# The decay-weighted q products (MT) made on VectorE instead of GpSimd, in an attention and expert kernel

**Profiler page.** One profiled execution on the slowest core, in us unless ns is written; L12 is line 12 of the kernel. 1 busy time (PEld: TensorE's weight loads), 2 busy tenths in 40 slices (PEclk: granted clock), 3 DMA queues, 4 the chain that ended last, 5 costly groups with the idle time before them and its releaser, 6 DMA issues.

```text
span 3361.7 us, 56634 instructions
## 1 busy us (share of the span) xinstructions
PE 2980.8 (89%) x18444; PEld 2450.7 (73%) x18444; DVE 3021.0 (90%) x9165; ACT 1792.1 (53%) x4175; POOL 2365.7 (70%) x2522
## 2 busy tenths in 40 slices
PE   7843899999999999999999999999999999999997
PEld 4421777777777777777877777777877787777876
DVE  4997899999999999999999999999899999999996
ACT  3321555555555555556555555556555555555554
POOL 0004777787777877777777877777777877777774
PEclk9976999999999999999999999999999999999999
DMA  1002455545555455545545455545545455544552
GB/s 61 1 1 80 133 149 134 138 134 146 149 135 138 131 149 142 138 129 140 153 132 136 133 147 142 140 124 140 152 132 137 134 146 144 138 128 136 155 137 81
DMA packets 541829, 428.00 MB, mean 127 GB/s; under 512 B 247008, under 2 KB 450784, under 8 KB 541536
## 3 DMA queue, kind: packets, MB, share of 16 engines
q1 hardware_dynamic: 476000, 222.98, 24.4%
q0 software_dynamic: 65536, 201.39, 22.3%
HBM read 345.61 MB, written 45.09 MB: 116 GB/s over the span
## 4 chain that ended last, share of the span: by engine, by line
DVE 42%; PE 37%; ACT 12%; issue 6%; POOL 1%; another core or an unknown queue 1%; DMA 1%; POOLq 1%; SPq 0%; DVEq 0%; ACTq 0%
DVE mix L1228 11%; PE ps L584 7%; DVE qkv L1187 6%; PE ps L526 5%; PE ps L569 4%; PE ps L522 4%; PE ps L505 4%; DVE outer L1240 4%; DVE xr L1244 3%; PE ps L576 3%; PE ps L556 3%; ACT L824 2%; ACT L841 2%; PE ps L539 2%; DVE rows L1207 2%
## 5 line engine op out<-in xcount | busy, mean ns | idle before, releaser
L958 POOL DMA_INDIRECT rows<-table,idx_all x1024 | 1231.0, 1202 | 370.7 <-issue 282.4
L813 ACT ACTIVATE qkv<-qkv 128x512 f32<-128x512 f32 x256 | 160.9, 629 | 579.8 <-DVE qkv L1187 452.0
L556 PEld LDWEIGHTS ps<-X,AT 128*128 128x128 f32 x3072 | 367.5, 192 | 62.5 <-issue 42.9
L556 PE MATMUL ps<-X,AT 128*128 128x128 f32 x3072 | 385.8, 277 | 23.5 <-issue 15.4
L576 PE MATMUL ps<-XT,E 128*128 128x128 f32 x3072 | 400.4, 277 | 0.0
L1228 DVE SCALAR_TENSOR_TENSOR mix<-rows,zc,mix 128x256 f32<-128x256 f32 x896 | 391.9, 504 | 7.4 <-ACT zc L824 7.4
L576 PEld LDWEIGHTS ps<-XT,E 128*128 128x128 f32 x3072 | 368.7, 192 | 0.0
L946 POOL COPY gn<-gates 128x8 f32<-128x8 f32 x64 | 12.4, 194 | 505.7 <-SPq L330 268.2
L942 POOL TENSOR_SCALAR xg<-xg,rms 128x128 f32<-128x128 f32 x520 | 357.1, 702 | 7.0
L950 POOL TENSOR_SCALAR gm<-cst,gn 128x128 f32<-128x128 f32 x512 | 341.3, 683 | 6.4
L1175 DVE TENSOR_TENSOR E<-ps,cst 128x512 f32<-128x512 f32 x384 | 256.7, 688 | 74.2 <-PE ps L556 70.0
(11 more groups left out here) (165 smaller groups left out, 6470.2 us busy)
## 6 DMA issues: line engine op xcount, KB each, us to landing
Wvz<-wvz SPq DMA_DIRECT2D x64, 512.0 KB, 3.2
xb<-xnT SPq DMA_DIRECT2D x64, 512.0 KB
whole<-AT SPq DMA_DIRECT2D x128, 256.0 KB
X<-whole SPq DMA_DIRECT2D x128, 256.0 KB, 4.3
XT<-whole SPq DMA_DIRECT2D x128, 256.0 KB, 4.7
wo<-woh SPq DMA_DIRECT2D x65, 256.0 KB
Wkq<-wkq SPq DMA_DIRECT2D x64, 256.0 KB, 2.9
rows<-table,idx_all POOLq DMA_INDIRECT x1024
```

The source lines that it names most:

```text
L556: done = mm(ps[:, g, (a % 4) * P:(a % 4 + 1) * P], AT_b[:, a, :], src[:, a, :], start=True, stop=True)
L958: pool.indirect_dma_start(rows[:, m, :], None, table[:, :], bass.IndirectOffsetOnAxis(ap=idx_all[:, f // 4, c:c + 1], axis=0)).then_inc(ga ...
```

**Old kernel.**

- time, median of 3 runs: 3351.63 us (3351.44 to 3358.79)
- the profiled execution: its time, its span: 3363.52 us, 3361.7 us
- mean granted clock of TensorE: 0.958
- TensorE (PE) busy: 2980.8 us (89%)
- VectorE (DVE) busy: 3021.0 us (90%)
- ScalarE (ACT) busy: 1792.1 us (53%)
- GpSimd (POOL) busy: 2365.7 us (70%)
- chain that ended last: DVE 42%, PE 37%, ACT 12%, issue 6%
- GpSimd making MT (L987): 163.9 us, 128 times, 1304 ns each

**Task.**

```python
q, k, v = silu(conv4(x @ w_qkvz))             # per head, width 128
beta, g = sigmoid(b), -exp(A_log) * softplus(a + dt_bias)
q, k = l2norm(q) * DK ** (-0.5), l2norm(k)
def step(state, inp):
    state = state * exp(g_t)
    delta = (v_t - einsum('bhkv,bhk->bhv', state, k_t)) * b_t
    state = state + einsum('bhk,bhv->bhkv', k_t, delta)
    o = einsum('bhkv,bhk->bhv', state, q_t)
y = rmsnorm(out * silu(z)) * norm_w           # then @ w_out
# the expert layer, for the rows picked by top_k
z = act(einsum('btd,bthkd->bthk', h, down_embed[indices]) * softmax(sc))
out = einsum('bthk,bthkd->btd', z, up_embed[indices])
```

**Patch.** The two operations that make MT leave GpSimd's program and go into VectorE's, as `output_weights`, between the masking of kq and the second expert mix. The semaphore that reports MT is now counted by VectorE; VectorE's own wait for it goes away, TensorE and ScalarE wait for the renamed one. GpSimd goes from norm straight to the wait ahead of the second gathers.

```diff
@@ TensorE and ScalarE @@
-                        pe.wait_ge(sm["mt_p"], last("mt_p"))
+                        pe.wait_ge(sm["mt_v"], last("mt_v"))
...
-                    act.wait_ge(sm["mt_p"], last("mt_p"))
+                    act.wait_ge(sm["mt_v"], last("mt_v"))
@@ GpSimd, one_pass @@
                 pool.wait_ge(sm["ssk_v"], at("ssk_v", 2))
                 pool.tensor_tensor(norm2[nx][:, :], ss[:, :, :].rearrange("p w t -> p (w t)"), both, ALU.pow).then_inc(sm["norm_p"], 1)
-                pool.wait_ge(sm["exp_done"], at("exp_done", 2))
-                pool.wait_ge(sm["kq_v"], at("kq_v", 1))
-                for g in range(2):
-                    pool.tensor_tensor(MT2[nx][:, 4 * g:4 * g + 4, :].rearrange("p (t r) i -> p t r i", r=R),
-                                       kq[:, 2 * g:2 * g + 2, :].unsqueeze(2).broadcast_to([P, 2, R, P]),
-                                       DT[:, 4 * g:4 * g + 4, :].rearrange("p (t r) i -> p t r i", r=R), ALU.mult).then_inc(sm["mt_p"], 1)
                 if n is not None:
                     pool.wait_ge(sm["mix_v"], at("mix_v", 1))
                 gather(f, 1)
@@ VectorE, one_pass @@
+                def output_weights():
+
+                    dve.wait_ge(sm["kq_v"], at("kq_v", 1))
+                    for g in range(2):
+                        V.tensor_tensor(MT2[nx][:, 4 * g:4 * g + 4, :].rearrange("p (t r) i -> p t r i", r=R),
+                                        kq[:, 2 * g:2 * g + 2, :].unsqueeze(2).broadcast_to([P, 2, R, P]),
+                                        DT[:, 4 * g:4 * g + 4, :].rearrange("p (t r) i -> p t r i", r=R), ALU.mult).then_inc(sm["mt_v"], 1)
...
                         dve.wait_ge(sm["norm_p"], last("norm_p"))
-                        dve.wait_ge(sm["mt_p"], last("mt_p"))
...
                 if front:
                     causal_part()
+                    output_weights()
                 if back:
                     expert_mix(1)
```

More of the change, by code:

```diff
@@ L145, in program @@
                  "km_v kq_v ssk_v s_v at_v e_v conv_v ys0_v r1_v ys1_v xg_v acc_v rms_v elim_v dot_v "
-                 "gn_p gm_p cols_p norm_p mt_p rms_p y_p zero_p scal_step silu_e sim_v mix_v "
+                 "gn_p gm_p cols_p norm_p mt_v rms_p y_p zero_p scal_step silu_e sim_v mix_v "
                  "h2_s gate_v gate_s half_v o1_v invt_out invt_in").split()
@@ L172, in program @@
                    s_v=1, at_v=2, rms_v=1, mix_v=1, elim_v=1, ys0_v=2, ys1_v=2, r1_v=4, acc_v=2, cols_p=1, zero_p=1,
-                   gn_p=1, gm_p=8, rms_p=1, y_p=8, norm_p=1, half_v=1, o1_v=1, mt_p=2, w_vz=32, xb_in=16, wo_in=16, w_kq=32,
+                   gn_p=1, gm_p=8, rms_p=1, y_p=8, norm_p=1, half_v=1, o1_v=1, mt_v=2, w_vz=32, xb_in=16, wo_in=16, w_kq=32,
                    blocks_out=32, blocks_in=16, inv_out=16, inv_in=32, invt_out=16, invt_in=32)
```

**Estimate beforehand.** The stretch was taken to hang on VectorE, whose scaled Y TensorE awaits: 1.35 us added, 1.95 removed, 0.6 us a pass gained, 38 us over 64 passes, or 3313 us. Predicted 3315 us, between 3285 and 3350.

**After the run.** New time over old: 0.9771, so faster.

| | before | after |
|---|---|---|
| time, median of 8 runs | 3351.88 us (3348.14 to 3358.79) | 3275.46 us (3268.53 to 3285.12) |
| span of the profiled execution | 3361.7 us | 3274.6 us |
| mean granted clock of TensorE | 0.958 | 0.971 |
| VectorE busy | 3021.0 us | 2958.3 us |
| GpSimd busy | 2365.7 us | 2176.3 us |

The ratio is 0.9771, with a 95% interval of 0.9757 to 0.9786: the kernel is 2.3% faster, about 77 us. VectorE took over 128 operations and is nevertheless busy for 63 us less.

The account below looks back on a forecast made before the run.

Parts of the forecast that it names:

- the hold: On VectorE while GpSimd makes MT: an add, small outer products and subtractions run long, losing 1.6 to 2.0 us a pass.
- the term for what the change removes: VectorE's loss beside GpSimd's two MT operations, said to go with the change: 1.95 us a pass off the chain.
- where TensorE's own products set the pass: Caveat on the 0.6 us a pass net gain: part may be lost at TensorE's products; no size given.
- The price: Two added 128x512 operations on VectorE, both inputs in SBUF: 1.3 to 1.4 us a pass, 1.35 in the sum.
- The way to slower: GpSimd's scaling of xg or power holds VectorE's new operations: 86 us cost, 3438 us; slower given 0.12.
- Off the chain: GpSimd's own time, 2.69 us a pass less; second gathers start up to 2.7 us sooner, which no wait asks for.

**Why the prediction had the direction and not the size.**

**The main cause.** GpSimd's two products with both inputs in SBUF held VectorE's operations with two inputs in SBUF, in the stretch where TensorE waits for VectorE. With MT set to zero by memsets, so with these products on neither engine and TensorE's work unchanged, the kernel took 0.9532 of the time before, 157 us less (148 to 166). Making them on VectorE costs 80 of those 157 us, and 77 are left: 3351.88 to 3275.46 us.

**What was right.** The prediction read the hold from VectorE's own rows: small outer products with a mean of 597 ns that take 0.18 us alone. After the change they take 175. The size of the hold was nearly right also: 1.95 us a pass was forecast, and the rows that shortened give 128.6 us, 2.0 a pass, with the mixes some 135 us, 2.1 a pass. With two-input products of constants put on GpSimd in the kernel after, the holds came back on whatever VectorE had there, and the time rose to 3444.4 us in a single run. With memsets as long as the products on GpSimd nothing was held. The Trainium skill says this in "SBUF — State Buffer", section "Who interferes with whom": a VectorE instruction with two SBUF inputs contends with a GpSimd instruction that reads SBUF, and not with one that only writes. The runs agree for the products and the memsets: 1.49 us for the add beside the former, 0.42 beside the latter. They do not for GpSimd's power of 128x8, which reads SBUF too: beside it the add kept its 0.42 us, and the measurement decides.

**The step that failed.** It was the term for what the change removes: 1.95 us a pass, 125 us in all, measured 157. The sum took VectorE's held time as the whole of it and put at nothing what the wait does to TensorE's clock; it expected that, if anything, a part would be lost "where TensorE's own products set the pass". It was the other way about. TensorE did not only wait for the held VectorE. In 31 of 64 passes its clock stood at its lower level (0.50) right after the idle time; in one of them eight 128x256 products took 3.04 us there and the next eight, at the full clock, 1.89. VectorE then waited for products of TensorE, 32 us in all, of which 5 are left after the change. With five unused products on TensorE in that wait, MT still on GpSimd and as much of VectorE held as before, the lower level vanished there, VectorE's waits fell to the same 5 us, and 20 us were gone (12 to 28), of which 8 may come of VectorE's reaching that place 0.13 us a pass sooner. Held operations (129 us), faster mixes (392 us of busy time before, 385 with MT left out, some 7) and the clock (12 to 20) make 148 to 156 of the 157 us. That these three add up is a sum over different runs, not a measurement of its own. Nor did the change keep all of the clock's part: after it, 15 passes have a fall at another place, where before had 8.

**The price.** Forecast 1.35 us a pass, 86 us; the runs give 80. In the trace the first of the second mixes starts only about 1.1 us later in its pass; before, VectorE had stood 0.11 us in the mean ahead of it waiting for ScalarE, and that wait is filled.

**How the net came out double.** The forecast of 38 us was a difference, 125 less 86. The first term was a fifth too small, the second 7% too large. Such errors in two large terms made a net gain of 77 us, twice the forecast, and 3275.46 us lies outside the range of 3285 to 3350.

**The way to slower.** It was that GpSimd's scaling of xg or its power would hold the new products on VectorE. The products take 689 ns, as long as their like elsewhere (693), so they were not held. It was GpSimd that paid: its scaling of xg went from 702 to 782 ns in the mean, 1.06 us for the 121 that ran beside the products and 0.70 for the others, and the time went down all the same.

**Off the chain.** The second gathers, which after the change start 1.5 us sooner behind the masking of kq, were said to be worth nothing. With MT left out, a GpSimd that was busy 153 or 64 us in that place gave 3190.1 and 3190.98 us, so that holds. One thing stays open. Three longer memsets on GpSimd in the kernel after cost 29 us: in 32 passes a report of TensorE reached VectorE up to 2.16 us late, with VectorE held nowhere and no fall of the clock at that wait. Its cause was not found. In the traces before and after the change no pass but the last waits as long there, so it is no part of the gain.

**What to carry to other kernels.**

Look for small VectorE operations with a mean far over their shortest time, and see what GpSimd runs beside them: an operation of two SBUF inputs on GpSimd can cost VectorE most of its own length (here some 1.05 us for 1.30), so moving it to VectorE, which did it here in 0.69 us, may be worth it though VectorE is the fuller engine. Price both terms on their own, then add what the waiting engine loses after its idle time: read the granted clock right behind the waits that will shrink. Where the forecast is a small difference of two large terms, the range has to be that of the terms.

**What was not expected of the hardware.**

- A power of 128x8 on GpSimd held nothing. In the kernel after it ran for 1.66 us beside the last mixes and the add, and the add took its 0.42 us. The products of 128x512 held one operation each until about their own end: two of 2.50 us together beside operations of 1.28 and 1.19 us.
- The clock after an idle wait: the lower level followed the wait of about 2.1 us in the mean in 31 of 64 passes, and none of 64 when the wait was 0.90 us, or 0.80 with the unused products. A longer wait did not bring it more often: with two-input products put back on GpSimd the wait was 2.96 us in the mean, and the lower level followed in 29 of 64.
- A report of TensorE that came 2.4 us after the recorded end of its products, in half the passes of one run, unexplained.
